# Seven unseeded score pairs in the banks of the shared ring, and a new order of steps

### What is the reference?

```python
# layer 0
q = x @ Wq + bq;  k = x @ Wk + bk
scores = where(adj == 0, -1e18, q @ k.T / 16)
attn = where(adj == 0, 0.0, softmax(scores))
x = layer_norm(x + (attn @ x) @ Wc) * gamma + beta
# layer 1, 8 heads of 32
q, k, v = heads(x @ Wq.T + bq), heads(x @ Wk.T + bk), heads(x @ Wv.T + bv)
logits = q @ k.T / sqrt(32) + log(clip(adj, 1e-8))
out = merge(softmax(logits) @ v) @ Wo.T + bo
x = layer_norm(x + out) * gamma + beta
```

### What does the change do?

A new kind of step, borrow, names a score pair that gets no seed. The two tiles of such a pair take two places in the four-bank ring, in the order in which the list has their scores1 step, instead of the two ST banks. The scores matmul then waits until the use of that bank four places earlier has been drained; whatever takes the bank next waits for the pair's exponential. Pairs that keep the ST banks now wait for the exponential of the last pair that was worked there, which may lie further back than two tiles. The seven pairs, as (graph, quad, pair), are (0, 2, 1), (0, 3, 1), (0, 6, 1), (1, 2, 0), (1, 3, 0), (1, 3, 1) and (1, 6, 0).

The list is also arranged anew over its whole length. Both clips of the adjacency now stand between the first graph's norm0 and its transposes; the first used to stand ahead of the first graph's u steps, and the second behind those transposes. The log of the second graph's adjacency stands ahead of that graph's score0. VectorE has seven masks instead of six, GpSimd nine instead of ten: VectorE's are now (0, 6, 0), (1, 2, 0), (1, 2, 1), (1, 3, 0), (1, 3, 1), (1, 6, 0) and (1, 11, 0).

The diff, with the list cut to the stretches that matter here:

```diff
 ORDER = [
...
-    (0, 'u', 0), (0, 'bias'), (1, 'split', 0), (1, 'split', 1), (0, 'clip'), (0, 'u', 1), (0, 'u', 2), (0, 'u', 3),
...
-    (1, 'u', 1), (1, 'u', 2), (1, 'u', 3), (0, 'transpose', 0), (0, 'transpose', 1), (1, 'clip'), (1, 'floor'),
...
+    (0, 'stats0'), (1, 'q0', 0), (1, 'q0', 1), (1, 'u', 0), (1, 'u', 1), (1, 'u', 2), (0, 'norm0'), (0, 'clip'),
+    (1, 'u', 3), (1, 'clip'), (0, 'transpose', 0), (0, 'transpose', 1), (1, 'log'), (1, 'score0', 0),
...
-    (0, 'max1', 1, 13), (0, 'max1', 1, 14), (0, 'max1', 1, 15), (0, 'scores1', 2, 0), (0, 'denominators1', 0),
-    (0, 'scores1', 2, 1), (1, 'max1', 0, 4), (1, 'max1', 0, 5), (1, 'max1', 0, 6), (1, 'max1', 0, 7),
-    (1, 'residual'), (0, 'scores1', 3, 0), (0, 'mrow1', 1), (0, 'scores1', 3, 1), (0, 'mask', 2, 1),
...
+    (0, 'max1', 1, 13), (0, 'max1', 1, 14), (0, 'max1', 1, 15), (0, 'denominators1', 0), (0, 'borrow', 2, 1),
+    (0, 'scores1', 2, 0), (1, 'max1', 0, 5), (1, 'max1', 0, 6), (0, 'scores1', 2, 1), (0, 'scores1', 3, 0),
+    (0, 'scores1', 3, 1), (0, 'mrow1', 1), (0, 'borrow', 3, 1), (1, 'q1', 1), (0, 'seed1', 4, 0),
...
-    (1, 'scores1', 2, 0), (1, 'mrow1', 1), (1, 'values1', 0), (1, 'mask', 2, 0), (1, 'scores1', 2, 1),
-    (1, 'denominators1', 0), (1, 'scores1', 3, 0), (1, 'mask', 3, 0), (1, 'denominators1', 1), (1, 'scores1', 3, 1),
...
+    (1, 'scores1', 1, 1), (1, 'scores1', 2, 0), (1, 'borrow', 3, 0), (1, 'mrow1', 1), (1, 'denominators1', 0),
+    (1, 'mask', 2, 0), (1, 'mask', 2, 1), (1, 'scores1', 2, 1), (1, 'scores1', 3, 0), (1, 'mask', 3, 0),
+    (1, 'scores1', 3, 1), (1, 'seed1', 4, 0), (1, 'denominators1', 1), (1, 'values1', 0), (1, 'values1', 1),
...
@@ -118,12 +120,24 @@
         ahead = min(n for n, s in enumerate(order) if s[1] == "ahead")
         assert all(s[0] == 1 and s[1] == "project" for s in order[ahead:] if s[1] in MISC_DRAIN)
         assert all(order.index((1, "ahead", s[2])) < order.index(s) for s in order if s[:2] == (1, "project"))
-        self.uses = [s for s in order if s[1] in MISC_DRAIN]
+        borrowed = [s for s in order if s[1] == "borrow"]
+        assert all(not is_seeded(s[2]) and order.index((s[0], "scores1") + s[2:]) < ahead for s in borrowed)
+        self.uses = []
+        for s in order:
+            if s[1] in MISC_DRAIN:
+                self.uses.append(s)
+            elif s[1] == "scores1" and (s[0], "borrow") + s[2:] in borrowed:
+                self.uses += [s + (0,), s + (1,)]
         self.place = {s: n for n, s in enumerate(self.uses)}
         self.empties = {}
         done = {"act": 0, "dve": 0}
         place = {s: n for n, s in enumerate(order)}
-        for s in sorted(self.uses, key=lambda s: place[(s[0], DRAINED_AT.get(s[1], s[1])) + s[2:]]):
+        fills = 0
+        self.fills = {}
+        for s in self.uses:
+            fills += s[1] != "scores1"
+            self.fills[s] = fills
+        for s in sorted((s for s in self.uses if s[1] != "scores1"), key=lambda s: place[(s[0], DRAINED_AT.get(s[1], s[1])) + s[2:]]):
             e = MISC_DRAIN[s[1]]
             done[e] += 1
             self.empties[s] = (e, done[e])
@@ -132,7 +146,13 @@
         return self.place[step] % MISC_BANKS
 
     def filled(self, step):
-        return self.place[step] + 1
+        return self.fills[step]
+
+    def borrows(self, step):
+        return step in self.place
+
+    def score_tile(self, step, tile):
+        self.empties[step] = ("exp", tile)
 
     def emptied(self, step):
         return self.empties[step]
@@ -343,6 +363,7 @@
         banks_primed = sem("banks_primed")
         scores_filled = sem("scores_filled")
         exp_done = sem("exp_done")
+        misc_drained["exp"] = exp_done
         masked_pool = sem("masked_pool")
         masked_dve = sem("masked_dve")
         values_summed = sem("values_summed")
@@ -404,6 +425,25 @@
             if halved(g, quad):
                 return (g * QUADS + HALVED_FROM) * PER_GROUP + (quad - HALVED_FROM) * 2 + min(n, 1) + 1
             return (g * QUADS + quad) * PER_GROUP + n + 1
+
+        scored = [s for s in ORDER if s[1] == "scores1"]
+        own = [s for s in scored if not misc.borrows(s + (0,))]
+        for s in scored:
+            if misc.borrows(s + (0,)):
+                for n in range(2):
+                    misc.score_tile(s + (n,), tile_count(s[0], s[2], 2 * s[3] + n))
+
+        def score_bank(g, quad, pair, n):
+
+            step = (g, "scores1", quad, pair, n)
+            return MISC[misc.bank(step)] if misc.borrows(step) else ST[n]
+
+        def score_bank_free(eng, g, quad, pair, n):
+
+            at = own.index((g, "scores1", quad, pair))
+            if at:
+                s = own[at - 1]
+                eng.wait_ge(exp_done, tile_count(s[0], s[2], 2 * s[3] + n))
 
         def half_bank(half):
 
@@ -685,21 +725,25 @@
                     pe.wait_ge(mrow_loaded[g][group], DMA)
                     pe.wait_ge(key_ones[g], DMA)
                 for n in range(2):
-                    tile = tile_count(g, quad, 2 * pair + n)
+                    step = (g, "scores1", quad, pair, n)
                     if is_seeded(quad):
                         pe.wait_ge(seeded, 2 * seeds.index((g, quad, pair)) + n + 1)
-                    elif tile > 2:
-                        pe.wait_ge(exp_done, tile - 2)
+                    elif misc.borrows(step):
+                        before = misc.before(step)
+                        pe.wait_ge(misc_drained[before[0]], before[1])
+                    else:
+                        score_bank_free(pe, g, quad, pair, n)
+                    bank = score_bank(g, quad, pair, n)
                     if halved(g, quad):
                         q = columns(half_of(quad))
                         for i in range(2):
                             h = PER_GROUP * group + 2 * n + i
-                            mm = pe.matmul(by_head(ST[n])[:, i, :], KS[g][:, h, quarter(k)], QS[g][:, h, q],
+                            mm = pe.matmul(by_head(bank)[:, i, :], KS[g][:, h, quarter(k)], QS[g][:, h, q],
                                            start=not is_seeded(quad) and i == 0, stop=True, skip_group_check=True)
                         mm.then_inc(scores_filled, 1)
                         continue
                     h = PER_GROUP * group + 2 * pair + n
-                    pe.matmul(ST[n][:], KS[g][:, h, quarter(k)], QS[g][:, h, :],
+                    pe.matmul(bank[:], KS[g][:, h, quarter(k)], QS[g][:, h, :],
                               start=not is_seeded(quad), stop=True, skip_group_check=True).then_inc(scores_filled, 1)
 
             def sums1(g, quad, bank, first):
@@ -878,7 +922,8 @@
                         act.wait_ge(denominators_summed, quad_count(g, quad) - WEIGHT_BUFFERS)
                     for n in range(2):
                         act.wait_ge(scores_filled, tile_count(g, quad, n))
-                        act.activation(PR[quad % WEIGHT_BUFFERS][:, 2 * n:2 * n + 2, columns(half)], by_head(ST[n]), ACT.Exp,
+                        act.activation(PR[quad % WEIGHT_BUFFERS][:, 2 * n:2 * n + 2, columns(half)],
+                                       by_head(score_bank(g, quad, pair, n)), ACT.Exp,
                                        scale=SCALE1).then_inc(exp_done, 1)
                     return
                 if quad_count(g, quad) > WEIGHT_BUFFERS and pair == 0:
@@ -888,7 +933,7 @@
                 for n in range(2):
                     h = 2 * pair + n
                     act.wait_ge(scores_filled, tile_count(g, quad, h))
-                    act.activation(PR[quad % WEIGHT_BUFFERS][:, h, :], ST[n][:], ACT.Exp,
+                    act.activation(PR[quad % WEIGHT_BUFFERS][:, h, :], score_bank(g, quad, pair, n)[:], ACT.Exp,
                                    scale=SCALE1).then_inc(exp_done, 1)
 
             def log_adjacency(g):
@@ -904,9 +949,7 @@
                     act.wait_ge(banks_primed, 1)
                 act.wait_ge(adj_logged[g], len(LOG_TILES))
                 for n in range(2):
-                    tile = tile_count(g, quad, 2 * pair + n)
-                    if tile > 2:
-                        act.wait_ge(exp_done, tile - 2)
+                    score_bank_free(act, g, quad, pair, n)
                     if halved(g, quad):
                         act.activation(by_head(ST[n]), ADJ[g][:, k, columns(half_of(quad))].unsqueeze(1)
                                        .broadcast_to([P, 2, N // 2]), ACT.Copy, scale=SEED).then_inc(seeded, 1)
```

More of the change, by code:

```diff
@@ L35 @@
 ORDER = [
-    (0, 'prepare', 'folded'), (0, 'split', 0), (0, 'split', 1), (0, 'q0', 0), (0, 'prepare', 'bias'), (0, 'q0', 1),
[5 rows of a table removed]
-    (1, 'u', 1), (1, 'u', 2), (1, 'u', 3), (0, 'transpose', 0), (0, 'transpose', 1), (1, 'clip'), (1, 'floor'),
[36 rows of a table removed]
-    (0, 'project', 2), (1, 'high_output', 0), (0, 'project', 3), (0, 'stats1', 1), (0, 'stats1', 2),
[3 rows of a table removed]
```

(21 more changed lines are left out.)

### What did one profiled run look like?

The page is one execution under the profiler, slowest core; times in us unless marked ns, Lnnn a source line. Parts: engine busy times, 40 slices in busy tenths (PEclk is TensorE's granted clock), DMA queues, the critical chain, the costliest instruction groups (busy, mean ns, idle before and its releaser), DMA issues.

```text
span 160.3 us, 2648 instructions; the slowest of 8 cores (159.2 to 160.3 us)
## 1 busy us (share of the span) xinstructions
PE 149.0 (93%) x932; PEld 92.5 (58%) x932; DVE 112.0 (70%) x238; ACT 95.5 (60%) x184; POOL 79.7 (50%) x87
## 2 busy tenths in 40 slices
PE   5999998999999889998799999999999999999870
PEld 1678877889787466576574355233323234859450
DVE  2146944698377999877769797868997341769873
ACT  3045538506845406069757797897997678967330
POOL 1000820923006804930019699979992370798930
PEclk9999999999999999999999999999999999999996
DMA  4799995000002841514306712660000000001032
GB/s 136 194 278 343 211 322 191 2 0 4 4 0 65 225 105 31 137 41 108 86 0 155 215 31 50 166 177 4 4 0 0 2 4 2 0 4 42 24 119 80
DMA packets 10045, 14.27 MB, mean 89 GB/s; under 512 B 2096, under 2 KB 6064, under 8 KB 10032
## 3 DMA queue, kind: packets, MB, share of 16 engines
q1 hardware_dynamic: 8496, 10.96, 24.0%
q0 software_dynamic: 1536, 3.15, 7.7%
HBM read 6.69 MB, written 1.05 MB: 48 GB/s over the span
## 4 chain that ended last, share of the span: by engine, by line
PE 78%; DVE 9%; ACT 8%; issue 2%; DVEq 0%; POOL 0%; POOLq 0%; ACTq 0%
PE scores L702 11%; PE misc L572 9%; PE misc L625 8%; PE denominators L737 7%; PE values L737 7%; PE misc L670 5%; PE misc L591 4%; PE misc L605 4%; PE scores L697 3%; PE misc L763 3%; PE scores L507 3%; PE values L728 2%; PE denominators L728 2%; PE misc L658 2%; ACT XNH L868 2%
## 5 line engine op out<-in xcount | busy, mean ns | idle before, releaser
L1083 DVE TENSOR_REDUCE mx<-misc 128x1 f32<-128x512 f32 x64 | 40.2, 681 | 4.7 <-PE misc L670 4.7
L436 POOL DMA_DIRECT2D KS<-K1H x32 | 16.1, 507 | 30.9 <-DVE K1L L1025 30.9
L1227 POOL TENSOR_TENSOR PR<-PR,ADJ 128x1024 f32<-128x1024 f32 x10 | 23.7, 2385 | 14.5 <-ACT PR L891 9.3
L891 ACT ACTIVATE PR<-scores 128x512 f32<-128x512 f32 x48 | 26.1, 596 | 8.0 <-PE scores L702 7.6
L702 PE MATMUL scores<-QS,KS 97*128 97x512 f32 x48 | 19.2, 463 | 0.0
L702 PEld LDWEIGHTS scores<-QS,KS 97*128 97x128 f32 x48 | 8.0, 187 | 15.6 <-ACT PR L891 7.8
L625 PE MATMUL misc<-U,P 128*128 128x257 f32 x64 | 15.2, 385 | 0.6 <-DVE X L1062 0.5
L670 PE MATMUL misc<-K1H,Q1H 32*128 32x512 f32 x64 | 13.1, 494 | 1.2 <-ACT ROWS L854 0.6
L914 ACT ACTIVATE scores<-ADJ 128x512 f32<-128x512 f32 x24 | 13.6, 612 | 0.0
L625 PEld LDWEIGHTS misc<-U,P 128*128 128x128 f32 x64 | 11.7, 189 | 3.1 <-issue 1.6
L1096 DVE TENSOR_TENSOR PR<-PR,ADJ 128x1024 f32<-128x1024 f32 x6 | 10.9, 1812 | 3.5 <-ACT PR L891 2.9
(11 more groups left out here) (172 smaller groups left out, 319.6 us busy)
## 6 DMA issues: line engine op xcount, KB each, us to landing
ADJ<-adj_t SPq DMA_DIRECT2D x2, 1024.0 KB, 12.3
KS<-K1H POOLq DMA_DIRECT2D x32, 64.0 KB, 2.3
QS<-Q1H SPq DMA_DIRECT2D x32, 64.0 KB, 2.2
P<-x_t SPq DMA_DIRECT2D x4, 256.0 KB, 7.7
X<-x SPq DMA_DIRECT2D x2, 512.0 KB, 13.9
KS<-K1L POOLq DMA_DIRECT2D x16, 64.0 KB, 2.3
QS<-Q1L SPq DMA_DIRECT2D x16, 64.0 KB, 2.4
out<-X SPq DMA_DIRECT2D x4, 256.0 KB, 2.4
```

The source lines that it names most:

```text
L436: queue.dma_start(stack[row:row + DK, PER_GROUP * group + h, :].bitcast(F32), src[part, group, :].bitcast(F32)).then_inc(loaded[g][group], ...
L891: act.activation(PR[quad % WEIGHT_BUFFERS][:, h, :], ST[n][:], ACT.Exp, scale=SCALE1).then_inc(exp_done, 1)
L1083: dve.tensor_reduce(mx1[g][:, group, h, t:t + 1], misc_bank(g, "max1", group, n)[:], AX.X, ALU.max, negate=True).then_inc(misc_drained["dv ...
L1227: pool.tensor_tensor(w, w, clipped, ALU.mult).then_inc(masked_pool, 1)
```

### How long did it take before?

| | |
|---|---|
| time, median of 3 runs | 162.21 us (162.01 to 162.39) |
| profiled execution, its own time | 162.06 us |
| span of the slowest core in the profile | 160.3 us |
| TensorE busy / its weight loads | 149.0 us (93%) / 92.5 us (58%) |
| VectorE / ScalarE / GpSimd busy | 112.0 us (70%) / 95.5 us (60%) / 79.7 us (50%) |
| TensorE's share of the chain that ended last | 78% |
| granted TensorE clock, mean by core | 0.990 to 0.996 |

### What was predicted before the run?

TensorE was taken to head the chain from about 71 us, though with waits. 162.2 - 1.7 (bank waits) - 0.7 (clip) + 0.7 (ring, mask) = 160.5 us; predicted 160.7 us, range 158.8 to 162.9.

### What happened to the run time?

The edit saved 1.6% of the run time.

The changed kernel takes 159.5 us (median of four executions; the three compared took 159.40 to 159.55 us) against 162.22 us: a ratio of 0.9835, 95% interval 0.9816 to 0.9854, or 2.7 us less. 160.7 us had been predicted.

What follows compares the result with a forecast made beforehand.

Steps and rivals of the forecast that it cites:

- Seven pairs lose 0.49 us of bank wait each: Layer-1 score phase: weight loads of seven unseeded pairs skip 0.49 us exponential waits, 3.4 us in all; half, 1.7 us, gained.
- The clip leaves the chain: Front: second graph's clip (1.22 us) moves ahead of the transposes, mostly into VectorE's 2.06 us idle time; 0.7 us gained.
- A charge of 0.7 us for the fuller ring and the mask on VectorE: Fourteen more ring uses let maxima's reductions hold TensorE longer; one mask moves to busier VectorE (1.81 us): 0.7 us lost.
- The way to the other side: Maxima queue 0.3 us at seven pairs, four GpSimd masks delay sums 1 us, no bank-wait gain: 163.5 us; slower 0.27.

### Why was the prediction right in direction and size, and wrong in its mechanism?

The main cause: from about 106 us on, TensorE's work comes in longer runs of one kind. A score pair right behind sums takes 0.66 us, right behind another pair 0.46; a block of sums in a joined run saves 0.13 us or more. Put onto the old kernel's first 106 us, the new list and banks of the rest gave 160.14 us, 2.1 of the 2.7 us. Moving two blocks of sums back between score pairs, with all banks kept, lengthened the chain by 0.63 us and the time by about 0.9: that much is shown directly. For the rest of the gain the pieces of the two chains speak: from 110 us to the first halved pair, score pairs take 0.8 us less and sums 0.5 us less. The ring banks are what makes such runs possible: in the new order without them, cores at full clock needed 162.9 to 163.6 us instead of 156.3 to 157.3, since each pair then waits for the exponentials of the one ahead. And they pay only with the masks done in time: with two of VectorE's masks back on GpSimd about 1 us was lost. How much earlier masks would give without the joined runs was not tried.

Step by step:

- **Seven pairs lose 0.49 us of bank wait each, half of 3.4 us reaches the end: 1.7 us.** This step failed. The 7.8 us of waits for an exponential weren't the price of a busy bank. Ahead of the first weight load behind a block of sums stands an idle time of 0.84 us, whatever ended it by the profile. Two loads of the changed kernel (L746, scores), both behind sums, show it:

```profile
113.59 0.30 PEld L746 LDWEIGHTS scores<-QS,KS 97*128 97x128 f32 x2 [0.84 <-issue]
...
116.66 0.30 PEld L746 LDWEIGHTS scores<-QS,KS 97*128 97x128 f32 x2 [0.84 <-ACT scores L957]
```

  The same 0.84 us with "issue", where the profile shows nothing that was waited for, and with a seed. It lies under running sums: those ahead of the first of these loads end at 113.66 us in the chain. The releaser's name only says which semaphore came last. With the seven pairs in ring banks and the old order, the rows put 2.5 us instead of 7.8 down to exponentials, every borrowed pair behind sums still took 0.66 us, and the time rose to 164.04 to 164.60 us.

  The Trainium skill, "TensorE: Matmul & The Clock Gate", The mechanism, says that a weight load overlaps running matmuls only where their row groups differ. Sums (128 rows) and scores (97 rows) share row groups, and the 0.84 us agree with that. The same section has a load for the background weight buffer pulled ahead of running matmuls as well. Scores behind scores share row groups too, and their loads (from 124.30 us on in the changed kernel) show no such idle time; no run here shows what tells the two cases apart.

- **The clip leaves the chain: 0.7 us.** This step failed. It did move into VectorE's idle time, and the maximum behind it started 1.1 us earlier. But TensorE was busy for 12.00 us between 40 and 52 us before and 11.96 after, and the layer-1 scores began at 71.40 and 71.37 us: it had work of its own to do, and in the changed kernel TensorE alone fills the chain from 38.0 to 51.1 us, up to the last layer-0 scores. A piece on the inferred chain gives time back only where the next engine stood idle for it.

- **A charge of 0.7 us for the fuller ring and the mask on VectorE.** Half right. The ring's cost is real: with the banks lent in the old order, two maxima behind a lent bank took 0.99 us, the two ahead of them 0.43. In the changed kernel the weight loads of the maxima wait 4.4 us for reductions instead of 3.0; but up to 110 us, where the first two lent pairs lie, the chain still gained 0.2 us. For the mask the sign was wrong: VectorE has one more and spends 8.9 us on masks instead of 10.9, as one takes 1.31 us on average instead of the 1.81 that had been counted.

- **The way to the other side, at 163.5 us: lent banks hold up the maxima by 0.3 us at each of seven pairs, four masks in a row on GpSimd delay the sums by 1 us, and nothing of the bank waits reaches the end.** These terms are 3.1 us, which gives 165.3 us, or 164.6 with the clip's 0.7 us, and not 163.5. With the banks lent in the old order the time did rise, to 164.04 to 164.60 us, but the chain has the hold-up at two places, around each of which 0.6 us were lost. In the changed kernel the four masks ran in a row (9.41 us), and the chain still gained 0.2 us up to 110 us. That the new list strings pairs and sums together, which can be read from it, was missed.

The sum was 160.5 us; the forecast of 160.7 us stands 0.2 us above it without a reason, and 1.2 us above the measured 159.5. 2.4 us had been credited to two steps that gave next to nothing by their own mechanism, and 0.7 us charged, while the 2.2 us that the chain gained behind 110 us weren't in the sum. That direction and size came out is largely luck.

### What carries over to other kernels?

Price a matmul by what stands ahead of it on TensorE: compare the same shape behind a different kind of work and behind its own kind before blaming the semaphore that the profile names. Spare PSUM banks are worth something only if the order uses them to join work of one kind; lent alone they lengthened this kernel by 1.2%. When such a run is joined, check what it will now need earlier (here the masks), and on which engine that is made.

### What did the runs show of the hardware?

Multiplications on GpSimd and VectorE with both inputs in SBUF hold each other up. With two masks put back on GpSimd, a mask on VectorE that ran beside them took 2.60 us, alone 1.23, and the two took 2.45 and 3.34 us, alone 2.38 each. The times look like turns: VectorE's mask ends 1.1 us behind GpSimd's first, and GpSimd's second 2.2 us behind VectorE's. The Trainium skill, "SBUF — State Buffer", Who interferes with whom, states that a VectorE instruction with two SBUF inputs contends with a GpSimd instruction that reads SBUF; this trace agrees, and both sides lost here.

In the new order without ring banks, TensorE waited for exponentials on all cores around 125 to 130 us and was busy for 3.6 to 4.3 of these 5 us. On core 6 (3.75 us busy) the granted clock then was 0.50 from 132 to 135 us, 1.2 instead of 2.4 GHz, and 24 matmuls of sums took 4.03 us instead of 2.58. On core 3 (4.27 us) and on core 0 (3.64 us) it stayed at 1.00 up to 140 us. What tells them apart stays open.
